# A linear-attention layer: row scaling moved from VectorE to ScalarE, and the feed-forward bias added by a one-row matmul

**Profiler page.** How to read it: one execution, slowest core, us unless ns; L and a number is a source line. 1 busy time by engine, 2 the same in 40 slices (tenths; PEclk the granted TensorE clock), 3 DMA queues, 4 the chain that set the end, 5 groups by cost and what they waited for, 6 DMA issues and landing times. The chain is left out here.

```text
span 2466.3 us, 42230 instructions
## 1 busy us (share of the span) xinstructions
PE 2159.6 (88%) x11340; PEld 1444.1 (59%) x11340; DVE 1898.3 (77%) x4319; ACT 1565.4 (63%) x3029; POOL 838.8 (34%) x732
## 2 busy tenths in 40 slices
PE   5888789869999998799989989999996688888878
PEld 3444456533333332688868868887884455565557
DVE  4887899968888885688878877879786677777756
ACT  2444422327777776588778868877886466666654
POOL 1221144420000000455555545545655233333331
PEclk8999999969999998799999989999998699999989
DMA  3000000000000000200010010000000000000001
GB/s 86 0 0 0 1 1 0 0 1 1 1 1 0 1 0 1 69 1 0 1 35 0 0 35 0 0 0 1 0 0 1 20 21 18 23 18 22 18 5 35
DMA packets 22485, 25.65 MB, mean 10 GB/s; under 512 B 4029, under 2 KB 12874, under 8 KB 22346
## 3 DMA queue, kind: packets, MB, share of 16 engines
q1 hardware_dynamic: 18314, 20.79, 3.1%
q10 hardware_dynamic: 4032, 3.38, 0.5%
HBM read 13.67 MB, written 2.10 MB: 6 GB/s over the span
## 5 line engine op out<-in xcount | busy, mean ns | idle before, releaser
L1485 ACT ACTIVATE a_probs<-a_bank 128x512 f32<-128x512 f32 (+3 forms) x1024 | 480.3, 520 | 177.1 <-PE a_bank L1300 84.3
L2024 ACT ACTIVATE moe_h<-moe_bank,moe_bias 128x512 f32<-128x512 f32 x512 | 344.5, 683 | 108.8 <-PE moe_bank L1917 100.9
L1682 DVE TENSOR_REDUCE a_maxima<-a_best_scores 128x2 f32<-128x1024 f32 x256 | 303.7, 1221 | 70.3 <-PE a_best_scores L1279 70.1
L2080 POOL TENSOR_TENSOR moe_h_lo<-moe_h,moe_h_hi 128x512 fp32r<-128x512 f32 x192 | 288.9, 1512 | 173.5 <-ACT moe_h_hi L2018 173.5
L2190 DVE TENSOR_TENSOR moe_h_lo<-moe_h,moe_h_hi 128x512 fp32r<-128x512 f32 x320 | 248.0, 792 | 118.8 <-ACT moe_h_hi L2018 118.8
L2018 ACT ACTIVATE moe_h_hi<-moe_h 128x512 fp32r<-128x512 f32 x512 | 307.2, 627 | 49.3 <-DVE moe_v L2241 49.0
L1678 DVE CUSTOM_DVE_ANT_0 a_best_scores<-a_best_scores,a_after_q 128x512 f32<-128x512 f32 (+3 forms) x512 | 239.9, 519 | 120.8 <-PE a_best_scores L1276 112.6
L1314 PE MATMUL a_bank<-a_probs,a_vaug 128*32 128x512 f32 (+3 forms) x2048 | 241.2, 544 | 11.2 <-ACT a_oT L1447 6.3
L128 POOL TENSOR_TENSOR all_ln_rstd<-all_ln_var,all_minus_half 128x4 f32<-128x4 f32 x74 | 75.2, 1016 | 464.3 <-DVE all_ln_var L117 460.1
L1915 PE MATMUL moe_bank<-moe_x_hi,moe_w_hi 128*128 128x512 f32 x512 | 210.5, 411 | 0.8 <-DVE moe_x_lo L2185 0.8
L1917 PE MATMUL moe_bank<-moe_x_hi,moe_w_lo 128*128 128x512 f32 x512 | 203.5, 398 | 0.0
(11 more groups left out here) (324 smaller groups left out, 4666.4 us busy)
## 6 DMA issues: line engine op xcount, KB each, us to landing
a_k_one<-a_k_st SPq DMA_DIRECT2D x128, 64.0 KB, 2.0
moe_w<-L_ffn_w SPq DMA_DIRECT2D x4, 1024.0 KB, 5.5
out<-all_x SPq DMA_DIRECT2D x8, 256.0 KB, 2.3
load_raw<-L_ffn_We SPq DMA_DIRECT2D x1, 512.0 KB
all_w<-L_ffn_w ACTq DMA_DIRECT2D x2, 256.0 KB
all_w_hidden<-L_attn_W_hidden ACTq DMA_DIRECT2D x1, 256.0 KB
load_raw<-L_attn_qkv_w SPq DMA_DIRECT2D x1, 192.0 KB
load_raw<-L_attn_W_qkv SPq DMA_DIRECT2D x1, 192.0 KB
```

What stands on the lines that cost most here:

```text
L1485: act.activation(probs[kt][:, h, weights(kt, rows(kt))], bank[:, rows(kt)], ACT.Exp, scale=SCALE)\
L1682: last = dve.tensor_reduce(maxima[ug % 2][:, qt, h0:h1 + 1, ROW_MAX], bank, AX_X, ALU.max)
L2024: act.activation(h[:, f, :], bank[:, :], ACT.Gelu, bias=bias[par][:, e * F + f:e * F + f + 1])\
L2080: pool.tensor_tensor(h_lo[e % 2][:, f, :], h[:, f, :], h_hi[e % 2][:, f, :].bitcast(F32), ALU.subtract)\
```

**Starting point.**

| what | before |
|---|---|
| time, median of 3 | 2465.71 us (2458.39 to 2466.09) |
| profiled execution: its time, its span | 2468.03 us, 2466.3 us |
| first and last `kv` product of layer 1 (L953) start at | 312.3 us, 499.6 us |
| one batch, stretch 355.30 to 379.60: TensorE busy | 22.10 us |
| the same stretch: VectorE busy | 23.30 us |
| the same stretch: ScalarE busy | 7.15 us |
| the same stretch: GpSimd busy | 11.21 us |
| stretch 380 to 480: TensorE waits in L739 for the division on VectorE (L930) | 8.6 us in 4 times |
| the same stretch: TensorE waits in L783 for the gating product on VectorE (L937) | 4.0 us in 3 times |
| the same stretch: VectorE waits in L953 for the spread values (L757) | 2.9 us in 4 times |

**Computes.**

```python
xn = _layernorm(x, axis=-1)
s = _L1_attn_ref(xn, ...)
g = _silu(_L1_ffn_ref(xn, w1, b1, w2, b2))
x = x + s * g

# _L1_attn_ref (16 heads of 8 channels)
phi_q = jax.nn.relu(q) + EPS
phi_k = jax.nn.relu(k) + EPS
kv = jnp.einsum('bhnd,bhne->bhnde', phi_k, v)
S = jnp.cumsum(kv, axis=2)
out = jnp.einsum('bhnd,bhnde->bhne', phi_q, S)
out = out / denom                      # denom grows with the position
return out.transpose(0, 2, 1, 3).reshape(b, n, c) @ proj_w.T

# _L1_ffn_ref
h = jax.nn.gelu(jnp.einsum('bse,eh->bsh', x, w1) + b1, approximate=False)
return jnp.einsum('bsh,he->bse', h, w2) + b2
```

**Modification.**

`ln.vector_scale` on VectorE, four instructions that subtract a row's mean and multiply by its reciprocal deviation, is replaced by one small VectorE operation, `shift = -mean * rstd`, and four ScalarE activations, `x * rstd + shift`, between the third and the fourth Gelu. The bias b2 of the feed-forward, which VectorE added while it read Y from its bank, is put into the bank by four matmuls of one row of ones with one row of b2, one ahead of each tile's four products. ScalarE then reads Y from the bank for its Silu, where it read the SBUF copy of VectorE, and it is ScalarE that frees the bank.

```diff
--- before.py
+++ after.py
@@ -667,7 +667,8 @@
         phi_q, phi_k = pair("phi_q", [P, N]), pair("phi_k", [P, N])
         kv, sums, z = ([sb(f"{name}{i}", [P, N]) for i in range(n)] for name, n in (("kv", DEEP), ("sums", DEEP), ("z", DEEP)))
         oT, hT = sb("oT", [P, N]), sb("hT", [P, F, N])
-        y, g, sg = (sb(n, [P, T, D]) for n in ("y", "g", "sg"))
+        g, sg = (sb(n, [P, T, D]) for n in ("g", "sg"))
+        shift, ones = sb("shift", [P, T]), sb("ones", [1, P])
         spread_e = sb("spread_e", [P, HD, D], F32R)
         gather = sb("gather", [P, HD, D])
         per_head, spread, is_e = sb("per_head", [P, HEADS]), sb("spread", [HEADS, P]), sb("is_e", [P, HD])
@@ -680,9 +681,9 @@
             Ring(sem, "spread_v", bank[3:5], HD), Ring(sem, "qkv", bank[5:7], 4), Ring(sem, "summed", bank[7:8], 1)
         scale_bank = bank[7]
         per_head_done, spread_done, abs_ready, log_ready, scale_ready, scale_spread, scale_kept, split_ready, w_ready, \
-            hi_ready, sums_ready, z_ready, g_ready, dve_setup, dve_own, summed_step = (sem(n) for n in (
+            hi_ready, sums_ready, z_ready, shift_ready, dve_setup, dve_own, summed_step = (sem(n) for n in (
                 "per_head_done", "spread_done", "abs_ready", "log_ready", "scale_ready",
-                "scale_spread", "scale_kept", "split_ready", "w_ready", "hi_ready", "sums_ready", "z_ready", "g_ready", "dve_setup", "dve_own",
+                "scale_spread", "scale_kept", "split_ready", "w_ready", "hi_ready", "sums_ready", "z_ready", "shift_ready", "dve_setup", "dve_own",
                 "summed_step"))
         block = ctx.enter_context(nc.Block())
 
@@ -779,9 +780,10 @@
                         pe.wait_ge(products.free, turn)
                         pe.wait_ge(to_act.free, to_act.drained(b, F - 1))
                         for t in range(T):
+                            pe.matmul(bank[:, t * P:(t + 1) * P], ones[:, :], k.b2[0:1, :], start=True, stop=False)
                             for f in range(F):
                                 last = pe.matmul(bank[:, t * P:(t + 1) * P], hT[:, f, t * P:(t + 1) * P], k.w2[:, f, :],
-                                                 start=(f == 0), stop=(f == F - 1))
+                                                 start=False, stop=(f == F - 1))
                         last.then_inc(products.full, 1)
                     if kind != "last" and e >= 6:
                         project(b + 1, 1 - par, ((K, 1), (V, 2)) if e == 6 else ((Q, 0),))
@@ -817,11 +819,18 @@
                     bank, turn = to_act.job(b, par, f)
                     act.wait_ge(to_act.full, turn)
                     act.activation(hT[:, f, :], bank[:, :], ACT.Gelu, bias=k.col(V_B1 + f)).then_inc(to_act.free, 1)
+                    if kind != "last" and f == 2:
+                        act.wait_ge(shift_ready, b + 1)
+                        for t in range(T):
+                            last = act.activation(xn[:, t, :], k.x[:, bass.ds(T * (b + 1) + t, 1), :].rearrange("p a d -> p (a d)"),
+                                                  ACT.Identity, bias=shift[:, t:t + 1], scale=ln.rstd[:, t:t + 1])
+                        last.then_inc(ln.out_ready, 1)
                 if kind != "last":
                     high(qkv, b + 1, 1 - par, X, x_hi)
                     high(qkv, b + 1, 1 - par, V, v_hi[1 - par])
-                act.wait_ge(products.free, products.drained(b, Y))
-                act.activation(g[:, :, :], y[:, :, :], ACT.Silu).then_inc(g_ready, 1)
+                bank, turn = products.job(b, par, Y)
+                act.wait_ge(products.full, turn)
+                act.activation(g[:, :, :], bank[:, :].rearrange("p (t o) -> p t o", o=D), ACT.Silu).then_inc(products.free, 1)
 
             run(act, first, body, lambda: None)
 
@@ -877,6 +886,7 @@
             def channels():
 
                 dve.memset(gather[:, :, :], 0.0)
+                dve.memset(ones[:, :], 1.0)
                 setup.link(dve.tensor_reduce(is_e[:, :], k.ident[:, :].rearrange("p (h e) -> p e h", e=HD), AX_X, ALU.add))
 
             def selections():
@@ -933,7 +943,7 @@
                 bank, turn = products.job(b, par, S)
                 chain.begin(b)
                 dve.wait_ge(products.full, turn)
-                dve.wait_ge(g_ready, b + 1)
+                dve.wait_ge(products.free, products.drained(b, Y))
                 dve.tensor_tensor(sg[:, :, :], bank[:, :].rearrange("p (t o) -> p t o", o=D), g[:, :, :], ALU.mult)\
                    .then_inc(products.free, 1)
                 dve.wait_ge(products.free, products.drained(b, S))
@@ -963,19 +973,16 @@
                        .then_inc(sums_ready, 1)
                     if more and e == 0:
                         ln.vector_stats(dve, b + 1, x_of(b + 1))
+                    if more and e == 1:
+                        dve.wait_ge(ln.rstd_ready, ln.count(b + 1))
+                        dve.scalar_tensor_tensor(shift[:, :], ln.mean_var[:, :, 0], -1.0, ln.rstd[:, :], ALU.mult, ALU.mult)\
+                           .then_inc(shift_ready, 1)
                     if kind != "first" and e == 2:
                         divide(b - 1, 1 - par)
-                    if more and e == 2:
-                        ln.vector_scale(dve, b + 1, x_of(b + 1), xn)
                     if kind != "first" and e == 4:
                         add_in(b - 1, 1 - par)
                     if more and e == 5:
                         low(qkv, b + 1, 1 - par, X, 1, x_hi, x_lo)
-                    if e == 6:
-                        bank, turn = products.job(b, par, Y)
-                        dve.wait_ge(products.full, turn)
-                        dve.tensor_tensor(y[:, :, :], bank[:, :].rearrange("p (t o) -> p t o", o=D),
-                                          k.b2[:, :].unsqueeze(1).broadcast_to([P, T, D]), ALU.add).then_inc(products.free, 1)
                     if more and e == 6:
                         keys_and_values(b + 1, 1 - par)
                     if more and e == 7:
```

**Outcome.** New time over old: 1.0058, so slower.

The changed kernel takes 2479.87 us (2475.05 to 2483.44), the kernel before 2465.71 us. The ratio is 1.0058, with a 95% interval of 1.0044 to 1.0073: it is slower. The profiled execution took 2477.87 us, with a span of 2475.9 us.

What follows compares the result with a forecast made beforehand. The batch loop, carried by VectorE and TensorE in turn, was taken as the limit. Gains of 0.44 + 0.08 less 0.15 gave 0.37 us a batch, about 2.6 in seven, so 2463 us from 2465.71, range 2455 to 2470.

Steps and rivals of the forecast that it cites:

- The path: Linear-attention batch loop: VectorE carries it from the values' split to the division, then TensorE to the last spread matmuls.
- the bound: Removing the row scaling ahead of the gating product gives back at most the 1.34 us TensorE waited.
- The step that failed: Second feed-forward block: four one-row products add an estimated 0.90 us to the sixteen products' 3.59, at 0.224 each.
- -0.44 forecast for the same stretch: From the division on, the last spread comes 0.44 us sooner a batch, and VectorE waits there instead.
- The bias addition on VectorE: Ahead of the values' low half: removing its 0.58 us yields only 0.08, since that half waits for ScalarE's high half.
- The shift: Small operation added on VectorE, costing about 0.15 us a batch.
- The way to the other side: One-row products break the full-height run and cost twice, 1.8 us a batch; kernel 2470 us; slower by over 0.3%: 0.12.

**Why the prediction was wrong.**

The change moves the scaling of the rows from VectorE to ScalarE and lets four one-row matmuls add the bias ahead of each tile's products. The prediction gave 2463 us, faster by 2.6 us; it took 2479.87, slower by 14.2.

**Main cause.** The one-row matmuls lengthened the block of the second feed-forward product from 3.59 to 5.83 us a batch, and VectorE waits behind that block for the last spread values, 4.56 us where it waited 0.71. Eight times a batch the height of TensorE's work changed between one row and 128, and each stretch between two changes took 0.19 us longer. With the same bias added by four matmuls of 128 rows the block took 4.48 us and the kernel 2461.95 us, beside 2467.45 for the kernel before (ratio 0.998). With the one-row bias alone, and the scaling left on VectorE, it took 2485.71 us (1.0071). In the layer's last batch, with the full clock and no wait for the gating product in either kernel, the stretch from the division to the last `kv` product went from 9.90 to 12.16 us, by the block's lengthening alone. In five of six middle batches the TensorE clock fell as well, and a block as long without any one-row matmul did the same (below).

- **The path was read rightly.** It was said that VectorE carries the batch up to the division and TensorE from there to the last spread, so that VectorE's own saving behind the division is worth at most TensorE's 1.34 us of waiting for the gating product. With the scaling alone moved, the stretch from the division to the last `kv` product shortened by 1.50 us at the full clock (11.49 to 9.99), so the bound was slightly low. In the changed kernel the wait went, and VectorE's spare time turned into a longer wait. VectorE is less busy than before, 76% of the span against 77%, in a slower kernel. The 24.3 us that the prediction gave a batch are the length of the stretch in which VectorE was busy for 23.3; a batch took 24.63, which changes nothing in its sum.
- **The step that failed: four one-row products "add an estimated 0.90 in the same block".** That was the price of a 128-row matmul in the kernel before, and four matmuls of 128 rows did cost 0.89 (4.48 - 3.59). At one row they cost 2.24. Of a tile's 1.50 us, 0.41 is the one-row pair (the two records of one matmul), against 0.22 at full height, and the eight records up to the next one-row pair take 1.09 us, against 0.90. So each stretch between two changes of height lost 0.19 us, and seven of them make 1.33 of the 1.35 us between 5.83 and 4.48. One matmul of one row for all 512 columns, with two changes of height for eight, cost 1.05 us, 0.19 more than the 0.86 of such a pair at full height, and that kernel took 2465.32 us (0.9997).
- **What happens at a change of height.** The Trainium skill, "TensorEngine Tiling (Array Packing)", Key Properties, says that a change of the tiling mode drains TensorE. No run here shows whether one row and 128 are two such modes; what the trace shows is that at each change the weight load starts only with its own matmul (430.79 us for both), where with the bias added by 128-row matmuls it starts 0.11 us ahead (422.62 for 422.73). The Trainium skill, "TensorE: Matmul & The Clock Gate", section "Why this matters for your kernels", has a single matmul of 32 rows take as long as one of 128. The trace fits that once the changes are taken off: the one-row pair of 512 columns took 1.05 us, 0.19 of it for the change, against 0.86 at full height.
- **A term that was missing: the clock.** TensorE needed 6.67 us from the first add-up to the block, not the 5.10 that the prediction carried over, because the granted clock fell to 0.50 (1.2 GHz) behind its 2.2 us of waiting for the division in five of six middle batches. That is 1.57 us more, and it took back the 1.34 us of the wait that had gone. In the sixth, at the full clock, the stretch from the division to the last `kv` product took 12.32 us, 0.83 more than before, against 2.48 more in the five: the clock is 1.65 us of the loss there. In the kernel before, the clock fell in some batches as well, and the wait for the gating product hid it: 11.53 us against 11.49. With that wait gone it shows in full, 11.52 us against 9.99 with the scaling alone on ScalarE. A block of 5.73 us made wholly of 128-row matmuls also brought the clock down, in all but one middle batch, and took 2481.51 us (1.0069). So this loss comes with the longer block and needs no one-row matmul; why a longer block brings the clock down stays open.
- **The sum.** Longer block +2.24, slower way to it +1.57, wait gone -1.34: +2.47 a batch, where 2.48 was measured and -0.44 forecast for the same stretch. Five such batches, 0.83 in the sixth and 2.26 in the last make about 15.4 us, less about 0.05 a batch from VectorE's part; from the first `kv` product to the last it was 15.1.
- **The small terms.** The bias addition on VectorE was said to yield 0.08 us, since the low half of the values waits for ScalarE; it yielded 0.05 (2.92 to 2.87). The shift was put at 0.15 us and cost 0.01 (10.23 to 10.24): it took 0.14 us itself, and the scan behind it 1.88 where it had taken 1.94.
- **The way to the other side.** One-row products at twice the price and 2470 us had been named as that, with a chance of 0.12 for slower: the right mechanism, too small in size (1.8 us a batch for 2.24), and without the clock.

With the scaling alone moved, the kernel took 2461.59 us (0.9975). So the scaling on ScalarE gains a little by itself, and the one-row bias turns the whole into a loss.

**What to carry to other kernels.**

A bias as a one-row matmul isn't priced like its neighbours: between matmuls of full height it was 2.5 times as dear (2.24 against 0.89 us), so add it at full height, with a square of 1/128 and the bias on every row, or once for a whole bank. Moving work off the busiest engine gave back little more than the wait which the next engine had for it (1.50 us for 1.34). And a wait that goes may have been hiding another loss: look for batches in which the lower clock cost nothing before, and price the path with it.

**What the runs showed of the hardware.**

- A pair of one-row records of 128 columns between full-height ones took 0.41 us, a full-height pair 0.22, and eight full-height records between two one-row pairs 1.09 us against 0.90. Joined to 512 columns the one-row pair took 1.05 us, a full-height pair 0.86. So each of these three kinds of stretch between two changes of height lost 0.19 us.
- At a change of height the weight load started together with its matmul (430.79 us); between matmuls of full height it started 0.11 us ahead (422.62 for 422.73).
- The granted clock fell to 0.50 behind about 2.2 us of waiting in five or six of the six middle batches where the block took 5.7 to 5.8 us, and in one or two where it took 3.6 to 4.7, behind the same wait (one profiled execution of each of seven kernels). It cost 1.5 to 1.7 us each time that no other wait covered it (from the division to the last `kv` product 13.97 against 12.32 us, 13.77 against 12.21, 11.52 against 9.99).
